# A new table of places for the side work, and the first three score units of the maxima at the head of every half

### Which function is being tuned?

```python
x = x + attn_a(layernorm(x))   # 16 heads of 8, rope, causal softmax
x = x + ffn(layernorm(x))      # 8 experts, the best 2 of each token
x = x + attn_b(layernorm(x))   # q, k through log_map0 / exp_map0, logits = -(space_dot - time_dot) / sqrt(8)
x = x + ffn(layernorm(x))

attn = softmax(score, axis=-1)
out = einsum('bhqk,bhkd->bhqd', attn, v)
```

### What does the change do?

Three things are changed. In `PLACE` most side pieces get an earlier place: in phase a the preparation of batch b+2 ends at 1.04 in place of 1.28 and the normalisation of batch b+3 (`rstd`) stands at 0.34 in place of 1.50; in phase b the output and routing pieces end at 1.36 in place of 1.70 and the normalisation at 1.32 in place of 1.56. In `order` the first three s units of a half (SBANKS is 3) get place 0.0, so that all three engines have them ahead of the first e unit. On the queues of SyncE and GpSimd the order follows: the expert rows are loaded ahead of the stacks, the second part is written ahead of the maxima of the next batch, and in phase a GpSimd does the root of the normalisation first.

```diff
 PLACE = {
-    "a": {"oT0": 0.20, "oT1": 0.31, "oT2": 0.42, "oT3": 0.53, "onormT": 0.66, "oproj": 0.78, "rstd2": 1.02,
-          "norm2T": 1.20, "rec": 1.22, "logits": 1.34, "rexp": 1.62, "rank": 1.76,
-          "vproj": 0.24, "normT": 0.38, "proj0": 0.60, "proj1": 0.88, "proj2": 1.12, "proj3": 1.28, "rstd": 1.50,
+    "a": {"oT0": 0.20, "oT1": 0.30, "oT2": 0.40, "oT3": 0.51, "onormT": 0.64, "oproj": 0.77, "rstd2": 0.96,
+          "norm2T": 1.09, "rec": 1.11, "logits": 1.40, "rexp": 1.62, "rank": 1.78,
+          "vproj": 0.24, "normT": 0.36, "rstd": 0.34, "proj0": 0.52, "proj1": 0.70, "proj2": 0.90, "proj3": 1.04,
           "vcopy1": 0.16, "vcopy0": 1.16},
-    "b": {"oT0": 0.20, "oT1": 0.31, "oT2": 0.42, "oT3": 0.53, "onormT": 0.66, "oproj": 0.78, "rstd2": 1.02,
-          "norm2T": 1.17, "rec": 1.19, "logits": 1.30, "rexp": 1.56, "rank": 1.70,
-          "vproj": 0.23, "normT": 0.33, "proj0": 0.42, "proj1": 0.52,
-          "square": 0.60, "root": 0.74, "sinh": 0.92, "hypT0": 1.12, "hypT1": 1.24, "hypT2": 1.36, "hypT3": 1.48,
-          "rows": 0.98, "rstd": 1.20, "nc": 1.40, "ln": 1.56,
+    "b": {"oT0": 0.18, "oT1": 0.27, "oT2": 0.36, "oT3": 0.45, "onormT": 0.54, "oproj": 0.63, "rstd2": 0.84,
+          "norm2T": 0.93, "rec": 0.95, "logits": 1.02, "rexp": 1.24, "rank": 1.36,
+          "vproj": 0.23, "normT": 0.31, "proj0": 0.40, "proj1": 0.50,
+          "square": 0.58, "root": 0.70, "sinh": 0.88, "hypT0": 1.08, "hypT1": 1.20, "hypT2": 1.32, "hypT3": 1.44,
+          "rows": 0.94, "rstd": 1.07, "nc": 1.20, "ln": 1.32,
           "vcopy1": 0.16, "vcopy0": 1.16}}
@@ def order(ph, eng, e, s, at, end=SCORES_END):
-    items += [(p, ("s", i)) for i, p in enumerate(spread(maxima, end) if s else [])]
+    items += [(p if i >= SBANKS else 0.0, ("s", i)) for i, p in enumerate(spread(maxima, end) if s else [])]
@@ SyncE, batch
+                if following >= 3 and ph == "b":
+                    load_rows(b + 3, False)
                 if following >= 1:
                     for half in range(2):
                         stack(ph, b + 1, 1 - odd, half, not prev)
-                if following >= 3 and ph == "b":
-                    load_rows(b + 3, False)
                 max_rows(ph, b, odd, 1)
                 if following >= 2:
-                    write_parts(ph, b + 2, False, (0,))
+                    write_parts(ph, b + 2, False, (0, 1))
                 if following >= 1:
                     max_rows(ph, b + 1, 1 - odd, 0)
                 if following >= 2:
-                    write_parts(ph, b + 2, False, (1, 2))
+                    write_parts(ph, b + 2, False, (2,))
@@ GpSimd, batch
+                if following >= 3 and ph == "a":
+                    rstd_of(ph, 0, b + 3, "norm_var", "norm_rstd")
                 if following >= 3 and ph == "b":
                     add_expert_rows(b + 3)
                 if following >= 2 and ph == "b":
                     sinh_series(b + 2)
                 if prev:
                     rstd_of(ph, 1, b - 1, "norm2_var", "norm2_rstd")
-                if following >= 3:
+                if following >= 3 and ph == "b":
                     rstd_of(ph, 0, b + 3, "norm_var", "norm_rstd")
-                    if ph == "b":
-                        log_roots(b + 3)
+                    log_roots(b + 3)
```

### What does the profiler show before the change?

One profiled execution on the slowest core, in us unless ns is written; L12 is line 12 of the kernel. 1 busy time (PEld: TensorE's weight loads), 2 busy tenths in 40 slices (PEclk: granted clock), 3 DMA queues, 4 the chain that ended last, 5 costly groups with the idle time before them and its releaser, 6 DMA issues.

```text
span 1666.3 us, 32299 instructions
## 1 busy us (share of the span) xinstructions
PE 1229.4 (74%) x8800; PEld 699.5 (42%) x8913; DVE 1150.1 (69%) x3236; ACT 781.9 (47%) x1814; POOL 502.9 (30%) x465
## 2 busy tenths in 40 slices
PE   2588888889887199942467778787878788629993
PEld 1244444445443199941122323232323222219993
DVE  5676786787773566634778788878888788256764
ACT  0155555455555044412256666566666566504441
POOL 3210322322222245532423233424341401224551
PEclk9899999999998599965679999889999999959996
DMA  3321202202200278811220202121211210027885
GB/s 120 106 116 61 89 25 74 92 22 73 92 15 15 90 205 243 247 56 59 65 75 23 80 28 87 43 71 33 81 51 51 62 40 15 14 90 213 244 250 157
DMA packets 114820, 148.79 MB, mean 89 GB/s; under 512 B 17256, under 2 KB 84080, under 8 KB 114525
## 3 DMA queue, kind: packets, MB, share of 16 engines
q1 hardware_dynamic: 85256, 82.75, 15.8%
q10 hardware_dynamic: 20736, 47.49, 10.6%
q0 software_dynamic: 8704, 17.06, 2.9%
HBM read 99.69 MB, written 48.07 MB: 89 GB/s over the span
## 4 chain that ended last, share of the span: by engine, by line
PE 50%; DVE 20%; issue 11%; ACT 9%; DMA 4%; SPq 2%; ACTq 1%; POOL 1%; DVEq 0%; another core or an unknown queue 0%; POOLq 0%
PE ps L1583 8%; PE ps L1422 8%; PE ps L1596 8%; PE ps L1406 7%; PE ps L1388 6%; DVE negmax L1208 5%; ACT shared L698 4%; DMA stacks<-maxparts 2%; PE ps L1448 2%; PE ps L1509 2%; PE ps L1391 1%; SPq L473 1%; PE ps L1409 1%; DVE xn L889 1%; ACT oT L706 1%
## 5 line engine op out<-in xcount | busy, mean ns | idle before, releaser
L1208 DVE TENSOR_REDUCE negmax<-ps 128x1 f32<-128x512 f32 (+3 forms) x864 | 551.1, 662 | 208.7 <-PE ps L1391 113.8
L698 ACT ACTIVATE shared<-ps 128x512 f32<-128x512 f32 (+3 forms) x1024 | 500.7, 519 | 407.7 <-PE ps L1409 211.6
L1388 PE MATMUL ps<-stacks 128*128 128x512 bf16 (+3 forms) x969 | 322.6, 360 | 108.2 <-DVE negmax L1208 67.6
L1406 PE MATMUL ps<-stacks 128*128 128x512 bf16 (+3 forms) x967 | 335.6, 359 | 90.2 <-ACT shared L698 61.4
L1422 PE MATMUL ps<-shared,vones 128*16 128x512 f32 (+3 forms) x2048 | 241.7, 545 | 5.1 <-ACT oT L706 1.6
L1388 PEld LDWEIGHTS ps<-stacks 128*128 128x128 bf16 x1024 | 103.0, 101 | 305.0 <-DVE negmax L1208 204.0
L1406 PEld LDWEIGHTS ps<-stacks 128*128 128x128 bf16 x1024 | 101.5, 100 | 263.1 <-ACT shared L698 198.6
L609 POOL DMA_INDIRECT expert_lists<-rec_out,slots x128 | 126.6, 989 | 243.4 <-DVE rec_out L1174 208.4
L669 POOL DMA_INDIRECT expert_rows<-shared,row_ids x144 | 141.1, 980 | 177.0 <-DVE shared L1330 153.5
L1583 PE MATMUL ps<-shared 128*128 128x128 f32 x1152 | 158.0, 282 | 14.3 <-ACT shared L810 14.3
L815 ACT ACTIVATE shared<-ps,shared 128x128 f32<-128x128 f32 x288 | 89.9, 363 | 164.9 <-PE ps L1583 148.1
(11 more groups left out here) (190 smaller groups left out, 1479.5 us busy)
## 6 DMA issues: line engine op xcount, KB each, us to landing
shared<-in_wstream ACTq DMA_DIRECT2D x144, 322.0 KB
part_blocks<-parts SPq DMA_DIRECT2D x96, 144.0 KB
stacks<-part_blocks SPq DMA_DIRECT2D x64, 216.0 KB
part_blocks<-parts SPq DMA_DIRECT2D x96, 128.0 KB
stacks<-part_blocks SPq DMA_DIRECT2D x64, 192.0 KB
shared<-expert_lists SPq DMA_DIRECT2D x144, 66.0 KB
ystage<-expert_rows SPq DMA_DIRECT2D x16, 256.0 KB, 5.3
shared<-expert_rows SPq DMA_DIRECT2D x16, 256.0 KB
```

The source lines that it names most:

```text
L698: nc.scalar.activation(probs[:, quad % 4, h, 0:w], ps[:, SBANKS + i % EBANKS, 0:w], ACT.Exp, scale=SCALE).then_inc(s["exp_done"], 1)
L1208: nc.vector.tensor_reduce(negmax[:, half, :].rearrange("p (g t q) -> p g t q", g=2, q=NT)[:, g, h0:h0 + nh, q], ps[:, i % SBANKS, 0:nh * w ...
L1388: mm = nc.tensor.matmul(ps[:, i % SBANKS, o:o + w], qstacks[odd][:, first_tile(g) + h, q * P:(q + 1) * P], kstacks[odd][:, first_head(g) + ...
L1406: mm = nc.tensor.matmul(st[:, 0:S - q0], kstacks[odd][:, first_head(g) + h, kt * P:(kt + 1) * P], qstacks[odd][:, first_tile(g) + h, q0:S] ...
```

### How fast was the old version?

| | |
|---|---|
| time, median of 3 runs | 1667.45 us (1666.82 to 1670.15) |
| the profiled execution, its own time | 1668.29 us |
| its span in the profile | 1666.3 us |
| TensorE matmul busy | 1229.4 us (74%) |
| VectorE busy | 1150.1 us (69%) |
| ScalarE busy | 781.9 us (47%) |
| GpSimd busy | 502.9 us (30%) |
| mean granted TensorE clock, share of full speed | 0.891 |
| chain that ended last | PE 50%, DVE 20%, issue 11%, ACT 9%, DMA 4% |

### What happened to the run time?

The edit hardly moved the run time (+0.44%).

The change made the kernel 0.44% slower, little but clear of the noise: 1674.07 us (median of 7 runs, 1673.00 to 1678.79) against 1668.1 us for the kernel before in the same measurement; the ratio is 1.0044, with a 95% interval of 1.0030 to 1.0058. Forecast were 1645 us and a gain of 22 us; the time lies 1 us above the range.

What follows compares the result with a forecast made beforehand. No single engine was taken as full: the interleaved TensorE, VectorE and ScalarE's waits for each other set a half's length. 27 us from filled head gaps less 5 us for new places gave a 22 us gain: 1645 us, range 1615 to 1673.

Steps and rivals of the forecast that it cites:

- the price of the new places: First one and a half halves: denser side pieces, some met by in-order TensorE before VectorE is ready; 5 us set against the gain.
- The rival that the prediction named: Denser side pieces delay VectorE's maxima; TensorE's 40.4 us of waits in phase b double; about 1680 us; chance of slower 0.24.
- the gap at the head: Head of each half: three score units, about 1.1 us, fill TensorE's wait for maxima rows; 18 us phase b, 9 us phase a.
- nothing ahead: Head of a half: TensorE has no work before its first exponentials unit, which waits for DMA; 1.1 us a head in phase b.
- the 9 us that the prediction put down to heads of phase a: Phase a heads: 5.2 us in 8 waits plus one 3.8 us gap without releaser, all counted as gain.
- Phase a was right in its sign: Phase a: predicted 9 us faster, from score units moved into the gaps at its heads.

### Why was the prediction wrong?

**The main cause.** In phase b the new table moves the last output pieces (`rstd2`, `norm2T`, `rec`) from the second half of a batch into the first, and the routing pieces to an earlier place in the second. The first halves became longer for it, and the second halves hardly became shorter, because the last routing piece, `rank` (it turns the routing into places in the experts' lists), now runs beside GpSimd's split of a later batch's projected rows into bfloat16 parts. Small VectorE operations that read and write SBUF then wait until a long GpSimd operation ends: 3.30, 1.22 and 4.03 us in place of 0.17 us, in each of four batches, and 3.43 us once in a fifth. VectorE takes its list in order, so the maxima behind them come late, TensorE stands still for 3.53 and 5.05 us, and its mean granted clock in these four halves is 0.85 to 0.87.

The table gives sums over phase b, from its first transposition of maxima to its last, in the profiled executions (us; a stall is what a VectorE operation took above the shortest of its line and shape, where that is over 0.4 us):

| kernel | time, median | first halves (8) | second halves (7) | VectorE's stalls |
|---|---|---|---|---|
| before | 1668.1 | 282.4 | 293.8 | 34.4 |
| the change | 1674.07 | 301.5 | 289.0 | 35.5 |
| the change, `rank` moved from place 1.36 to 1.72 | 1637.1 | 306.4 | 248.5 | 9.0 |
| the change, GpSimd's split held back until the routing pieces have ended | 1626.95 | 300.8 | 242.0 | 0.0 |
| before, with the three score units at the head alone | 1665.19 | 281.5 | 287.7 | 34.8 |
| the change without these units | 1679.57 | 302.1 | 294.6 | 36.9 |

Two edits, one on either engine, remove the same overlap, and the second halves fall by 40.5 and 47.0 us while the first halves stay long. By the ratios the overlap costs the changed kernel 2.4 and 2.7%, some 41 and 45 us, which is more than its whole loss. But the overlap is not what the change added: the kernel before has stalls of nearly the same sum, at other operations. Added were the 19.1 us of the first halves, in which VectorE has 13.6 us more to do (221.7 us against 208.1 us), and the collision kept the second halves from paying them back. What the kernel before would gain without its own collisions was not run.

**The step that failed: the price of the new places.** The prediction set 5 us for the side pieces standing closer together, and in that term thought only of TensorE meeting a piece before VectorE is ready. The price was larger: the new table with the new order of the queues, without the score units at the head, made the kernel 0.58%, some 10 us, slower, and in phase b alone the price was 20.6 us (596.8 us against 576.2 us), since phase a became shorter. The prediction had asked what shares a place on the three ordered engines and not what GpSimd, which has no places in the table, does at that time. The kernel before held the warning: an operation on 4 elements a partition with 3.55 us in its timeline, in the same stretch as the split.

**The rival that the prediction named came true in good part.** It said that denser side pieces would hold VectorE back from its maxima, that TensorE's waits for them, 40.4 us in phase b, would double, and that the filled gap would merely move behind the head: about 1680 us. The waits rose to 75.9 us and the time to 1674.07 us. Two things are mixed in this rise. Waits of over 2 us, which are the collision's, went from 26.4 us (6 of them, between the first and the last transposition) to 38.1 us (9 of them), and none is left when the collision is taken away. Shorter ones went from 2.6 to 26.2 us, and 21.2 or 31.7 us of these stay without the collision; they go with the fuller places, as do the longer first halves. So density costs something, as the rival said, but it is outweighed by the second halves, which in the four batches fall to between 35.7 and 37.1 us without the collision, from 44 to 45 us before the change.

**The term that was mis-sized: the gap at the head.** The prediction counted 27 us for it. Measured alone on the old table the three units at the head were worth 0.31%, some 5 us: phase b became 6.9 us shorter and phase a not at all (434.8 us against 433.6 us). On the new table they were worth some 2 us, within the noise, and with `rank` moved away from most of the split 14 us. With the units alone on the old table, TensorE's wait for the rows of maxima fell from 18.0 to 9.6 us between 800 and 1450 us, and its wait for VectorE's maxima rose from 40.4 to 47.8 us. Two of the prediction's readings were wrong.

First, TensorE did not have "nothing ahead" of the first unit for the exponentials in phase b. Timeline of TensorE at a head, before and after:

```profile
1161.03 0.28 PE L1380 MATMUL ps<-const,negmax 128*32 128x128 f32 x1 [0.78 <-DVE negmax L1208]
...
1164.23 0.38 PE L1388 MATMUL ps<-stacks 128*128 128x512 bf16 x1
1165.55 0.39 PE L1406 MATMUL ps<-stacks 128*128 128x512 bf16 x1 [0.94 <-DMA stacks<-maxparts]
...
1168.38 0.38 PE L1388 MATMUL ps<-stacks 128*128 128x512 bf16 x1
```

```profile
1156.47 0.28 PE L1381 MATMUL ps<-const,negmax 128*32 128x128 f32 x1 [0.20 <-DVE negmax L1209]
...
1159.68 0.81 PE L1389 MATMUL ps<-stacks 128*128 128x512 bf16 x3
1160.92 0.60 PE L1407 MATMUL ps<-stacks 128*128 128x512 bf16 x2 [0.43 <-DMA stacks<-maxparts]
...
1163.30 0.39 PE L1389 MATMUL ps<-stacks 128*128 128x512 bf16 x1
```

One score unit stood ahead of it already (1164.23 us), so the change brings two. The first unit for the exponentials starts 4.52 us after the transposition before and 4.45 us after: it waits for the DMA in either kernel. And the fourth score unit comes 7.35 us behind the transposition before and 6.83 us after. The three units were early, the next place in the order was not, and the lead that the units bring has shrunk to 0.5 us when the row goes on. At the other heads of phase b the fourth unit comes between 1.3 us earlier and 2.7 us later than before.

Second, 3.8 of the 9 us that the prediction put down to heads of phase a were no wait for the maxima. The gap stands in front of the first score units themselves, and it is still there after the change, with 4.11 us, and so is the low clock behind it:

```profile
246.30 0.29 PE L1389 MATMUL ps<-stacks 128*128 128x128 bf16 x1 [4.11 <-issue]
...
248.41 0.64 PE L1407 MATMUL ps<-stacks 128*128 128x512 bf16 x1
```

In phase a it stands once, ahead of the fourth batch, where the second turn of the loop over batches begins. VectorE stands still there too, 3.34 us before and 3.79 us after, and the profile names no releaser for it either. In the kernel before four transfers of the queues that bring instructions (8 or 16 KB each) start between 249.95 and 254.05 us, where most stretches of 10 us have one or two; that would fit a wait for instructions, but no run tests it.

**Phase a was right in its sign for another reason.** It ends 9.4 us earlier. The score units at the head did not bring that; the table and the order of the queues did: from its first transposition to its last, phase a takes 433.6 us before, 434.8 us with the units alone, 423.2 us with the rest alone and 425.4 us with both. Its second halves fell from about 31.5 to 26.3 us. In the kernel before such a half shows long VectorE operations beside GpSimd's split (1.68 us for one on 32 elements a partition, 3.34 us for four that take 1.1 us elsewhere), 22.3 us of stalls in phase a as a whole, and the changed kernel has 0.6 us; that they are the reason was not tested by a run of its own. Against this stands a new wait for GpSimd: a normalisation of a later batch (`rstd`) needs a root that GpSimd makes only after the expert lists of the batch before have landed, and VectorE waited 4.25 and 4.45 us for it in two batches. With this piece moved from place 0.34 to 0.80 the kernel took 1665.64 us, about 12 us less than the change.

**What stays open.** The head's worth was 5 us on the old table, 2 us on the new one and 14 us with fewer stalls. That it is hidden behind stalls fits, but how much of it is left to find was not measured. The new order of the queues was never run without the new table, so their shares are not told apart. And the cure of the collision was never put on the old table: with 34.4 us of stalls in its phase b it may gain there as well.

### What carries over to other kernels?

Before pieces are moved on one engine, look at what the engine outside the ordered list (here GpSimd) does at their new place, and search both timelines for an operation on a few elements a partition that takes microseconds and ends together with an operation of the other engine. A gap filled at the head of a stretch pays as far as the units behind it move up as well, so measure where the next unit in the row comes (here the fourth), and not the first. Work that is moved from one stretch into another makes the first longer at once; look at what might keep the other from becoming shorter. Where a moved piece needs a result of another engine, find what that engine does before it, and in which batches.

### What was not expected of the hardware?

A VectorE operation on 4 to 8 elements a partition took 1.22 to 4.03 us beside GpSimd operations of 1.89 to 4.05 us and ended within 0.04 us of them, while reductions from PSUM kept their 0.69 us. The page "SBUF — State Buffer" of the Trainium skill, section "Who interferes with whom", states such a lock; what the runs add is its price through other engines. The stalls on these operations add up to 8.0 us in a half (8.55 us less three times 0.17 us). When `rank` was moved, one operation of 1.95 us remained beside the split, so the stalls fell by 6.3 us, and the half became 9.8 us shorter (46.8 to 37.0 us). Its granted clock was 0.85 with the stalls and 0.98 after the move; behind the wait of 3.53 us a 512-column matmul took 0.61 us, at the 1.2 GHz level, in place of 0.39 us at 2.4 GHz before it. Such a half had a granted clock of 0.82 to 0.93 in the kernel before, which had collisions too.
